# A recurrent layer's up projection as three products of rounded parts, with its skip term on ScalarE

**Profile.** How to read it: one execution, slowest core, us unless ns; L and a number is a source line. 1 busy time by engine, 2 the same in 40 slices (tenths; PEclk the granted TensorE clock), 3 DMA queues, 4 the chain that set the end, 5 groups by cost and what they waited for, 6 DMA issues and landing times.

```text
span 585.5 us, 8931 instructions
## 1 busy us (share of the span) xinstructions
PE 448.2 (77%) x2811; PEld 370.3 (63%) x2818; DVE 322.4 (55%) x982; ACT 280.0 (48%) x572; POOL 265.0 (45%) x309
## 2 busy tenths in 40 slices
PE   0670799999897999999999757418899999598500
PEld 0570799999897644555454456408898999597400
DVE  4565466333531359999999986663254334223072
ACT  2651344444464588988788765303434444142200
POOL 4057777777230524455000001767776435423464
PEclk9999999999999999999999956557989999799865
DMA  9994344424643200111000000113333345535342
GB/s 270 291 358 162 98 127 127 123 84 126 164 112 88 64 14 28 32 37 36 1 2 0 0 2 10 51 42 107 120 111 113 105 109 137 168 96 149 93 117 72
DMA packets 75233, 57.70 MB, mean 99 GB/s; under 512 B 8496, under 2 KB 67760, under 8 KB 75056
## 3 DMA queue, kind: packets, MB, share of 16 engines
q1 hardware_dynamic: 47408, 30.86, 18.1%
q0 software_dynamic: 8192, 16.79, 9.0%
q10 hardware_dynamic: 19584, 9.44, 5.4%
HBM read 30.46 MB, written 26.61 MB: 97 GB/s over the span
## 4 chain that ended last, share of the span: by engine, by line
PE 43%; DVE 23%; DMA 11%; issue 8%; POOL 8%; ACT 3%; SPq 2%; ACTq 0%; POOLq 0%; DVEq 0%
PE bank L1331 17%; POOL slot_rows L560 5%; PE bank L1319 5%; PE bank L1320 4%; PE bank L1321 4%; DMA seed<-slot_rows 4%; PE bank L1301 3%; DMA total<-slot_rows 3%; DMA slot_rows<-xn,sure 3%; DVE x_res L1103 2%; POOL sig_i L576 2%; DVE scan L1170 2%; DVE stats L837 2%; PE bank L1409 2%; PE bank L1315 1%
## 5 line engine op out<-in xcount | busy, mean ns | idle before, releaser
L576 POOL DMA_INDIRECT yg<-slot_rows,back x64 | 63.8, 997 | 85.2 <-DVE x_res L1103 66.1
L1054 DVE TENSOR_TENSOR y_rot<-bank,r_sb 128x256 f32<-128x256 f32 x64 | 27.1, 424 | 129.6 <-PE bank L1331 129.6
L725 ACT ACTIVATE fgt<-bank,p_sb 128x256 f32<-128x256 f32 x128 | 50.4, 475 | 99.6 <-PE bank L1321 99.6
L560 POOL DMA_INDIRECT slot_rows<-xn,sure x40 | 39.6, 990 | 125.1 <-DVE sure L923 112.9
L725 ACT ACTIVATE cand<-bank,p_sb 128x256 f32<-128x256 f32 x128 | 50.6, 475 | 67.1 <-PE bank L1321 67.0
L1319 PE MATMUL bank<-x_hi,w_hi 128*128 128x256 f32 x256 | 80.2, 313 | 1.1 <-DVE x_lo L1030 0.9
L1321 PE MATMUL bank<-x_hi,w_lo 128*128 128x256 f32 x256 | 74.5, 291 | 0.0
L1320 PE MATMUL bank<-x_lo,w_hi 128*128 128x256 f32 x256 | 74.5, 291 | 0.0
L1331 PE MATMUL bank<-w_two,fgt 128*128 128x128 f32 x512 | 64.1, 280 | 0.0
L1331 PE MATMUL bank<-w_two,cand 128*128 128x128 f32 x512 | 62.3, 275 | 0.0
L1331 PEld LDWEIGHTS bank<-w_two,fgt 128*128 128x128 f32 x512 | 61.9, 197 | 0.0
(11 more groups left out here) (261 smaller groups left out, 878.2 us busy)
## 6 DMA issues: line engine op xcount, KB each, us to landing
slot_rows<-y_rot ACTq DMA_DIRECT2D x70, 128.0 KB
slot_rows<-zeros SPq DMA_DIRECT2D x2, 2560.0 KB, 15.3
total<-slot_rows SPq DMA_DIRECT2D x38, 128.0 KB, 2.3
seed<-slot_rows SPq DMA_DIRECT2D x32, 128.0 KB, 2.4
x_res<-x SPq DMA_DIRECT2D x4, 512.0 KB, 6.3
w_two<-w_ffn SPq DMA_DIRECT2D x8, 256.0 KB, 9.0
out<-x_res SPq DMA_DIRECT2D x8, 256.0 KB, 2.3
ninp<-w_ffn SPq DMA_DIRECT2D x3, 512.0 KB, 3.1
```

The source lines that it names most:

```text
L560: po.indirect_dma_start(out=slot_rows, out_offset=bass.IndirectOffsetOnAxis(ap=idx[:, i:i + 1], axis=0), in_=xn_all[i // TB][:, i % TB, :] ...
L576: po.indirect_dma_start(out=dst[:, t, :], out_offset=None, in_=slot_rows[0:NST * P, :], in_offset=bass.IndirectOffsetOnAxis(ap=back[:, k, ...
L725: ac.activation(hT[s][:, c, :], ps_h[s][c], ACT.Gelu, bias=bias).then_inc(q.gelu_done, 1)
L1054: dv.tensor_tensor(y_sb[s], ps_y[s], bias.unsqueeze(1).to_broadcast([P, GT, D]), ALU.add).then_inc(q.y_ready, 1)
```

**Old kernel.**

- median of three runs: 587.86 us (585.62 to 590.76)
- the profiled execution: its time, its span: 587.29 us, 585.5 us
- busy over the span: TensorE, VectorE, ScalarE, GpSimd: 77%, 55%, 48%, 45%
- recurrent layer, by the timeline: about 196 to 340 us
- 250 to 267 us, a batch's time: TensorE, VectorE, ScalarE busy: 16.50, 16.59, 14.57 us of 17.00
- the same stretch: granted TensorE clock: 1.00 of full speed
- the skip term on VectorE, its starts in two batches one after the other: 243.03 and 260.58 us
- 340 to 396 us, the second routing: granted TensorE clock: 0.53

**Computes.**

```python
x_inner = einsum('bsd,ed->bse', x, w_up) + b_up          # 128 -> 2 * 256
x_min, z = split(x_inner, 2)
act = silu(causal_conv(x_min, conv_w, 4 taps) + conv_b)  # each channel alone
f, i, hidden = (einsum over pairs of channels)(act)      # w_f, w_i, w_h
...                                                      # gates normalised, scanned over the 512 tokens
h = h_t[:, -1:, :] + skip * act                          # the scan's last value and the skip term
out = einsum('bse,de->bsd', h * silu(z), w_down) + b_down
```

**Modification.** The up projection's weights (four taps and z) are split once into `up_w_hi` and `up_w_lo` by VectorE, one at a time behind groups 20 to 24 of the first expert stage. The transposed input is rounded as ScalarE copies it from PSUM (`a_hi`), and VectorE subtracts that from PSUM (`lower`), between the scans of the batch before and the total. Each product of the projection becomes three. `mix` is cut in two: skip times act plus the scan's last value goes to ScalarE, behind the sigmoids and ahead of the seeds (for the last batch it stays on VectorE), and the product with silu(z), now `gate_out`, goes behind the total of the next batch on VectorE. Buffers are shared: the input's lower part lies with the expert stage's `x_hi` and `x_lo`, the routing's `xnT` in `act[2]`, the unsplit weights in `act[0]` and `act[1]`.

```diff
 # ScalarE
             def columns(b):
                 ac.wait_ge(a_xnT_ps, b + 1)
-                ac.activation(xnT[b % 2][:, KSZ - 1:], ps_t[:], ACT.Copy).then_inc(a_xnT_sb, 1)
+                ac.activation(a_hi[b % 2][:, KSZ - 1:], ps_t[:], ACT.Copy).then_inc(a_xnT_sb, 1)
...
+            def mix(b):
+                h = act[b % NACT]
+                for c in range(NC_):
+                    n = b * NC_ + c
+                    ac.wait_ge(a_scan, n + 1)
+                    ac.activation(h[:, c, :], h[:, c, :], ACT.Identity, scale=p_sb[:, C_SKIP + c:C_SKIP + c + 1],
+                                  bias=scan[c][:, S - 1:S]).then_inc(a_mix, 1)
...
                 sigmoids(b)
+                if b:
+                    mix(b - 1)
                 ac.preload_act_table_set("natural_log_exp_and_others")
                 seeds(b)
 # VectorE
+                def split_up(j):
...
+                    split(up_w_hi[:, j, :], up_w_lo[:, j, :], w, up_split, j * 2 + 1).then_inc(up_split, 1)
...
+                    if m == 0 and 2 * E + 4 <= n <= 2 * E + 4 + KSZ:
+                        split_up(n - 2 * E - 4)
...
+            def gate_out(b):
+                s, h = b % 2, act[b % NACT]
                 for c in range(NC_):
                     n = b * NC_ + c
                     dv.wait_ge(a_mix, n + 1)
...
                 invert(b)
                 terms(b)
                 scans(b)
-                mix(b)
+
+            def lower(b):
+
+                dv.wait_ge(a_xnT_sb, b + 1)
+                if b == 0:
+                    dv.wait_ge(moe[0].up_done, NG * NI)
+                dv.tensor_tensor(a_lo[b % 2][:, KSZ - 1:], ps_t[:], a_hi[b % 2][:, KSZ - 1:], ALU.subtract).then_inc(a_lower, 1)
...
+            lower(0)
             for b in range(B):
                 if b + 1 < B:
                     scale_x(b + 1)
...
                 if b == B - 1:
                     route_stats(1, 0)
+                if b + 1 < B:
+                    lower(b + 1)
                 totals(b)
+                if b:
+                    gate_out(b - 1)
                 if b + 2 < B:
                     take(b + 2)
...
             mix(B - 1)
+            gate_out(B - 1)
 # TensorE, head(b)
+                    cols = slice(c * P, (c + 1) * P)
                     for k in range(KSZ):
-                        pe.matmul(ps_c[c][:], conv_up[:, k, c * P:(c + 1) * P], xnT[s][:, k:k + S],
-                                  start=(k == 0), stop=False)
+                        for w in (up_w_hi, up_w_lo):
+                            pe.matmul(ps_c[c][:], w[:, k, cols], a_hi[s][:, k:k + S], start=(k == 0 and w is up_w_hi), stop=False)
+                    if c == 0:
+                        pe.wait_ge(a_lower, b + 1)
+                    for k in range(KSZ):
+                        pe.matmul(ps_c[c][:], up_w_hi[:, k, cols], a_lo[s][:, k:k + S], start=False, stop=False)
...
-                    pe.matmul(ps_c[c][:], wup_sb[:, INNER + c * P:INNER + (c + 1) * P], xnT[s][:, KSZ - 1:],
-                              start=True, stop=True).then_inc(a_z, 1)
+                    hi, lo = (v[:, KSZ, c * P:(c + 1) * P] for v in (up_w_hi, up_w_lo))
+                    pe.matmul(ps_c[c][:], hi, a_hi[s][:, KSZ - 1:], start=True, stop=False)
+                    pe.matmul(ps_c[c][:], lo, a_hi[s][:, KSZ - 1:], start=False, stop=False)
+                    pe.matmul(ps_c[c][:], hi, a_lo[s][:, KSZ - 1:], start=False, stop=True).then_inc(a_z, 1)
```

More of the change, by code:

```diff
@@ L60 @@
 LAG = 3
-N_MADE = 30
+N_MADE = 28
 N_PREP = 3 * 2 + 4 + 9
@@ L109, in macaron @@
         r_sb = sb("r_sb", [P, NROW])
-        wup_sb = sb("wup_sb", [P, 2 * INNER])
         wdn_sb = sb("wdn_sb", [P, NC_, D])
-        conv_up = sb("conv_up", [P, KSZ, INNER])
+        up_w_hi = sb("up_w_hi", [P, KSZ + 1, INNER], F32R)
+        up_w_lo = sb("up_w_lo", [P, KSZ + 1, INNER], F32R)
         conv_bias = sb("conv_bias", [P, NC_, KSZ])
@@ L129, in macaron @@
         xn = [sb(f"xn{s}", [P, TB, D]) for s in range(NXN)]
-        xnT = [sb(f"xnT{s}", [P, KSZ - 1 + S]) for s in range(2)]
+        a_hi = [sb(f"a_hi{s}", [P, KSZ - 1 + S], F32R) for s in range(2)]
         r_a = sb("r_a", [P, NT, E])
@@ L190, in macaron @@
         rest = [sb(f"rest{m}", [P, 1], I32) for m in range(2)]
-        x_hi = [sb(f"x_hi{s}", [P, GS], F32R) for s in range(2)]
-        x_lo = [sb(f"x_lo{s}", [P, GS], F32R) for s in range(2)]
+        x_parts = sb("x_parts", [P, 2, KSZ - 1 + S], F32R)
         xT = [sb(f"xT{s}", [P, GS]) for s in range(2)]
@@ L230, in macaron @@
         y_sb = [y_rot[:, s, :, :] for s in range(2)]
+        a_lo = [x_parts[:, s, :] for s in range(2)]
+        x_hi, x_lo = ([a_lo[k][:, KSZ - 1 + s * GS:KSZ - 1 + (s + 1) * GS] for s in range(2)] for k in range(2))
+        xnT = halves(act[2])
+        wup_sb = act[0][:, 0, :]
+        conv_up = act[1][:].rearrange("p c (k n) -> p (c k) n", n=INNER)
         xg_fb = [rows_of(act[2][:, 0, s * GS:(s + 1) * GS], GT) for s in range(2)]
@@ L334, in macaron @@
         a_xnT_sb = sem("a_xnT_sb")
+        a_lower = sem("a_lower")
+        pads = sem("pads")
+        up_split = sem("up_split")
         a_conv = sem("a_conv")
@@ L412, in _ @@
             fill_zeros(FB_TILE0 * P, FB_SLOTS, filled_fb)
-            sp.dma_start(wup_sb[:], w_up).then_inc(recur_in, 16)
+            sp.dma_start(wup_sb, w_up).then_inc(recur_in, 16)
             sp.dma_start(wdn_sb[:], w_down).then_inc(recur_in, 16)
@@ L513, in _ @@
             const(po.memset(gate_mask[:], 1.0))
-            for s in range(2):
-                const(po.memset(xnT[s][:, 0:KSZ - 1], 0.0))
             po.iota(iota_e[:], [[0, NT], [1, E]], base=0, channel_multiplier=0, allow_small_or_imprecise_dtypes=True).then_inc(made, 1)
@@ L659, in route_stage @@
                 ac.sem_inc(q.xnT_sb, 2)
+                if m:
+                    ac.wait_ge(a_down, B - 2)
                 def columns(b, s):
@@ L663, in columns @@
                     ac.wait_ge(q.logit, b + 1)
-                    ac.activation(xnT[s][:, KSZ - 1:], ps_xnT[s][:], ACT.Copy).then_inc(q.xnT_sb, 1)
+                    ac.activation(xnT[s], ps_xnT[s][:], ACT.Copy).then_inc(q.xnT_sb, 1)
                 ac.preload_act_table_set("sqrt_and_others")
@@ L1037, in take_x @@
                     if n < STATIC:
-                        split(x_hi[s][:], x_lo[s][:], ps_x[s], q.x_upper, n + 1).then_inc(q.xgT_sb, 1)
+                        split(x_hi[s], x_lo[s], ps_x[s], q.x_upper, n + 1).then_inc(q.xgT_sb, 1)
                     else:
@@ L1044, in split_w @@
                     split(w_hi[e][:], w_lo[e][:], w_raw[e], w_split, e * 2 + 1).then_inc(w_split, 1)
+                def split_up(j):
+                    if j < KSZ:
+                        dv.wait_ge(prep, 3 * NC_ + j + 1)
+                        w = conv_up[:, j, :]
+                    else:
+                        dv.wait_ge(recur_in, 32)
+                        w = wup_sb[:, INNER:]
+                    split(up_w_hi[:, j, :], up_w_lo[:, j, :], w, up_split, j * 2 + 1).then_inc(up_split, 1)
                 def take_y(n):
@@ L1172, in mix @@
             def mix(b):
-                s, h = b % 2, act[b % NACT]
+                h = act[b % NACT]
                 for c in range(NC_):
@@ L1196, in _ @@
             dv.wait_ge(made, N_MADE)
+            for v in (*a_hi, *a_lo):
+                dv.tensor_copy(v[:, 0:KSZ - 1], zeros[:, 0:KSZ - 1]).then_inc(pads, 1)
             conv_biases()
@@ L1255, in router @@
                         ins = pe.matmul(logit_of(i, i + 1)[:, 0, :],
-                                        xnT[s][:, KSZ - 1 + t * P:KSZ - 1 + (t + 1) * P],
+                                        xnT[s][:, t * P:(t + 1) * P],
                                         p_sb[:, C_WR:C_WR + E], start=True, stop=True)
@@ L1318, in up @@
                         hi, lo = (v[e][:, c * P:(c + 1) * P] for v in (w_hi, w_lo))
-                        pe.matmul(ps_h[s][c], hi, x_hi[s][:], start=True, stop=False)
-                        pe.matmul(ps_h[s][c], hi, x_lo[s][:], start=False, stop=False)
-                        pe.matmul(ps_h[s][c], lo, x_hi[s][:], start=False, stop=True).then_inc(q.up_done, 1)
+                        pe.matmul(ps_h[s][c], hi, x_hi[s], start=True, stop=False)
+                        pe.matmul(ps_h[s][c], hi, x_lo[s], start=False, stop=False)
+                        pe.matmul(ps_h[s][c], lo, x_hi[s], start=False, stop=True).then_inc(q.up_done, 1)
                 def down(n):
@@ L1378, in turn_x @@
                 if b:
-                    pe.wait_ge(a_xnT_sb, b)
+                    pe.wait_ge(a_lower, b)
                 for t in range(TB):
@@ L1430, in _ @@
             pe.wait_ge(bias_made, NC_ * KSZ + NC_)
+            pe.wait_ge(pads, 4)
+            pe.wait_ge(up_split, 2 * (KSZ + 1))
             for b in range(B):
```

**Outcome.** Slower: a run takes 1.5% more time than it did.

The changed kernel takes 597.63 us (median of ten runs, 595.04 to 605.19) where the kernel before took 588.75 us (ten runs, 585.62 to 591.71). The ratio is 1.0151, with a 95% interval of 1.0117 to 1.0184: slower by about 9 us. Each ratio here is taken over the executions within about 1.5% of the fastest of their kernel (fast ones), against executions of the kernel before measured alongside, so it need not be the quotient of two medians. The profiled execution of the changed kernel took 602.34 us, with a span of 600.5 us, so its trace holds more than the median difference; what lies outside the recurrent layer differs from one execution to the next.

A forecast was written before the change was run, and what follows sets the result against it. VectorE was taken to bound the recurrent layer. First period gaining some 0.8 us, five or six later ones losing 0.1 to 0.2 us each, and the last batch costing about 1 us were summed to +0.6 us: 588.5 us, range 584 to 593.

The forecast's parts named there:

- sum of +0.6 us: Whole kernel: first period's gain, later periods' small losses and the last batch's cost together, giving 588.5 us.
- The loop: Recurrent layer, total through rows, statistics, scaling, normalisation, silus, gate products and sig_i: from 16.5 to 17.6 us, ending last.
- VectorE's own loop: Recurrent layer: VectorE loses the skip term (0.89 us), gains the lower part (0.66 us), for a loop of 17.3 us.
- The first batch: First period of the recurrent layer: gains some 0.8 us.
- The layer's end: Last batch of the recurrent layer: the skip term ahead of the seeds costs about 1 us.
- TensorE's saving: Recurrent layer: about 1.6 us less of each batch's ten products, little on the path; shorter z products save 0.3 us.
- The way to slower: Product waits out sig_h and both skip terms, 0.9 us more in seven periods: 595 us; slower by over 1% 0.21.
- the splits of the weights: Expert stage: the splits were to fall in VectorE's gaps.

**Why the prediction was wrong.**

The forecast was 588.5 us, no change; measured were 597.6 us, slower by 1.5%. The main cause is where the gated product (with silu(z)) now stands. On VectorE it comes behind total and ahead of the rows and statistics that ScalarE waits for, and it has to wait there for the skip term that ScalarE makes only after all its sigmoids. So it lengthens by 1.73 us a loop through three engines, from total over rows, statistics and scaling (VectorE), normalisation and silus (ScalarE), gate products (TensorE) and sigmoids back to total. That loop rose to 18.1 us a batch and passed VectorE's old period of 17.5 us. With the skip term moved alone, and float32 products as before, the middle batches took 18.2 us and the kernel 596.0 us. With the product then put behind the statistics, and the scaling ahead of the addition to x and the candidates, the same batches took 17.25 us, with the same operations (the kernel took 594.7 us, as its end and the parts outside the layer were longer). That shows the loop to be the limit; no run tells which of these two moves gave how much.

The step that failed is the length of this loop, together with two terms beside it: the layer's end, and TensorE's clock, which was left at full without a reason. Forecast was a sum of +0.6 us (its own terms add up to +0.7 to +1.4 us). In the traces the layer and its end grew by 7.2 us. An estimate from the batch times of the two traces: the loop cost about 3.8 us in five batches, the end 3.0 us, one batch with a stretch at half clock about 1.65 us, and the first and last batches gave back 1.24 us.

- **The loop was named rightly, and its terms were mis-sized.** The forecast put 1.2 us for the product and 0.2 us for the wait into the loop and took 0.3 us out for shorter z products: 17.6 us, level with the old period. Measured are 1.73 us in (0.34 us of wait, and a product of 1.39 us whose second half waits as well, since the two skip terms take ScalarE 1.51 us) and 0.16 us out. The loop is 18.07 us. It had 1 us of slack, and now it is over the old period by about 0.55 us; the four middle batches lost 0.54 to 0.90 us each, where 0.1 to 0.2 us had been forecast.
- **VectorE's own loop was right.** The lower part takes 0.66 us, as the subtraction it was priced by, and 17.3 us was forecast for the loop. With product and scaling out of ScalarE's way, VectorE's loop ended last in the batches with full clock, and they took 17.43 and 17.48 us.
- **The first batch was right:** 0.8 us gained was forecast, 0.86 us was measured (16.90 to 16.04 us).
- **The layer's end was mis-sized.** About 1 us was forecast for the skip term ahead of the last seeds. The end grew by 3.0 us, and not through the seeds: the skip term and the product delay the next addition to x by 1.5 us, and the down projection that waits for it takes 1.4 us longer, at about half clock. The second part is not certain to come: with product and scaling moved, the same addition came as late and TensorE idled as long (3.42 us), but the clock stayed full there and the end took 6.37 instead of 7.78 us.
- **What a thinner TensorE does to its clock was missed.** TensorE's saving was counted as nothing but the shorter z products. But TensorE is busy 15.2 us of 18.1 us instead of 16.7 us of 17.5 us, and in one batch, after it had been busy 1.66 us of 4 us, it ran some 3.4 us at half clock; that batch took 19.75 us, about 1.65 us more than its neighbours. With product and scaling moved and three rounded products, three batches did this; with a fourth, superfluous product added in each convolution tap none did, and the layer was 2.55 us shorter. Each of these layers is one trace; over all executions the mean granted clock was 0.886 to 0.898 without the fourth product and 0.897 to 0.911 with it.
- **The way to slower that the forecast gave, 595 us, was the right one in kind, and its nearness in time is partly luck.** It had the product wait out sig_h and both skip terms, 0.9 us more in each of seven periods. Sig_h and part of the first skip term are hidden under total, and the middle batches lost 0.54 to 0.90 us in all; the rest of the time came from the end and the clock.
- The rounded products by themselves, with the skip term and the gated product left on VectorE ahead of total, cost time as well (595.4 us, ratio 1.0087), by another limit: VectorE's loop with the lower part in it is 18.1 us. The two costs don't add, as the longer of the two loops counts: the middle batches take 18.1 us with both.

Left open: of the 8.9 us between the medians, 7.2 us are seen in the layer and at its end. The other 1.7 us lie outside (7.8 us between the two traced executions), in parts whose traces differ from execution to execution: from the start to the first total the runs show 210.2 to 216.7 us, without a sign that the splits of the weights cost anything (210.2 to 216.7 us with them, 211.3 to 214.8 us without), and from the last inversion to the end 250.0 to 255.7 us. There the kernel before has the 250.0 us, and all six others are 1.1 to 5.6 us longer, so the change may have a share in it; one trace of each kernel doesn't tell. For the same reason the gains of the moved product and scaling show in the layer but not beyond doubt in the whole time (ratio 1.0106, 1.0050 to 1.0162, against 1.0151, 1.0117 to 1.0184).

Two things of the Trainium skill bear on this. Its page "ScalarE: Activation LUTs", section "Table sets: the hidden batching unit", says that cheap functions such as identity are part of every table set; the trace agrees, for the skip term (an identity with scale and bias) follows the sigmoids 0.49 us after the last one's start, with no load of 1.28 us between. Its page "TensorE: Matmul & The Clock Gate", Part 1, says that in the kernels measured there the clock took just two values, full and half; the trace agrees, as windows of 2 us within one rate show 1.00 or 0.50, and values between only where the rate changes inside the window.

**What to carry to other kernels.**

When an operation is moved off the fullest engine, add up every loop that passes through the engines of its new neighbours, and count waits at their full length: ScalarE, 83% busy before the change (14.57 of 17.55 us), became part of the loop that ends last. Operations that nobody needs soon (here the gated product, the addition to x and the candidates) belong behind the ones that another engine is waiting for (the statistics and the scaling). And work taken off TensorE was not free of cost here where it left gaps: look at the granted clock in the stretch after.

**What the runs showed of the hardware.**

- Rounded passes of 512 columns follow each other at 0.23 us, where a float32 product takes two passes of 0.43 us; three rounded passes save 0.16 us of 0.86 us.
- More TensorE work can make a stretch shorter: in the same order of operations, with 16.75 to 17.2 us of work in a middle batch the clock stayed at 1.00 in all seven batches; with 15.4 to 16.1 us it fell in three of the seven, which then took 1.0 to 1.6 us longer than the same batches with more work. The amount of work alone doesn't say when it falls: the changed kernel, with 15.2 us in 18.1 us, kept 1.00 in six of seven.
- The skip term of one half (128x512, float32) takes ScalarE 0.76 us (1.51 us for two), against 0.49 us on VectorE (0.97 us for two).
